# Output weights and the mixing stage's first attended rows loaded and split inside attention's last block

### Which function is being tuned?

```
w = softmax(mag, axis=-1)
out_r = einsum('bhnm,bhmd->bhnd', w, vr)        # attended rows, real part
out_i = einsum('bhnm,bhmd->bhnd', w, vi)        # and imaginary part
attn_r = out_r @ Wo_r.T + bo_r                  # output projection
attn_i = out_i @ Wo_i.T + bo_i
R = einsum('bnd,ned->bne', attn_r, int_Wr) - einsum('bnd,ned->bne', attn_i, int_Wi)
I = einsum('bnd,ned->bne', attn_r, int_Wi) + einsum('bnd,ned->bne', attn_i, int_Wr)
```

### Which lines change?

The mixing stage's buffers that outlive it (unit_0, head_hi, head_lo, top2_both) are allocated ahead of attention, and attention puts its own buffers into them: s_raw into unit_0, four of six weight pieces into head_hi, the keys kk into head_lo, the high halves of the values into top2_both. In attention's last block, when those are dead, the output weights are loaded into s_raw and split by ScalarE and GpSimd, and the first attended rows (rows 0 to 511 of the first vector, stored some blocks earlier) are loaded into w_stage and prod and split by ScalarE and VectorE. Mixing starts with the loads of the interaction weights.

```diff
-def attention_stage(nc, s_dram, w_qkv, b_qk, b_v, mask_dram, ident_dram, o_dram):
+def attention_stage(nc, s_dram, w_qkv, b_qk, b_v, mask_dram, ident_dram, o_dram, w_o, unit_0, head_hi, head_lo, top2_both):
+    QK_PIECES = 4
+    PARTS, COLS, EARLY = 2 * DT, 4 * P, 4
...
-        s_raw = sb("s_raw", [P, SLOTS, N * P], F32)
+        s_raw = unit_0[:].rearrange("p n c d -> p (n c) d")
...
+        def first_raw(i):
+
+            if i < EARLY:
+                return w_stage[:, i // 2, (i % 2) * COLS:(i % 2 + 1) * COLS]
+            return prod[:, i - EARLY]
... (SyncE)
-            for c in range(BT - 2, BT):
-                stores(c + BT, 1, c)
+            for i in range(PARTS):
+                sp.wait_ge(si_lo_made if i >= DT else sr_lo_made, LAST * DT + i % DT + 1)
+                sp.dma_start(s_raw[:, i], w_o[:, i]).then_inc(s_in[i], 16)
+            sp.wait_ge(w2_lo_made, PIECES)
+            for slot in range(2):
+                sp.wait_ge(o_stored[slot], 64 * (BT + COLS // P))
+            for i in range(EARLY):
+                sp.dma_start(first_raw(i), first_rows(i)).then_inc(w_in[i // 2], 16)
+            stores(LAST - 1, 1, BT - 2)
+            sp.wait_ge(reduced, 2 * LAST + 2)
+            for i in range(EARLY, PARTS):
+                sp.dma_start(first_raw(i), first_rows(i)).then_inc(first_o_in, 16)
+            stores(LAST, 1, BT - 1)
... (ScalarE)
+            def high_of_wo(i):
+                act.wait_ge(s_in[i], 16 * (LAST + 2))
+                act.wait_ge(proj_done, LAST * PROJ + QKB)
+                nc.scalar.copy(head_hi[:, i], s_raw[:, i]).then_inc(w_hi_made, 1)
+
+            def high_of_first(i):
+                act.wait_ge(s_done, (2 * LAST + 2) * G)
+                if i < EARLY:
+                    act.wait_ge(w_in[i // 2], 16 * (PIECES + 2))
+                else:
+                    act.wait_ge(first_o_in, 16 * (PARTS - EARLY))
+                nc.scalar.copy(head_lo[:, i], first_raw(i)).then_inc(first_hi_made, 1)
...
+                if ends:
+                    for i in range(PARTS):
+                        high_of_wo(i)
                 high_of_v(k, QKB)
                 root(k)
                 high_of_v(k, QKB + 1)
...
                 exponential(k)
+                if ends:
+                    high_of_first(0)
                 high_of_v(k, QKB + 2)
+                if ends:
+                    for i in range(1, EARLY):
+                        high_of_first(i)
                 high_of_v(k, QKB + 3)
...
             for h in range(HPP):
+                high_of_first(EARLY + h)
                 attended_out(LAST, HPP, h)
... (GpSimd)
             def body(k, ends=False):
-                if not ends:
+                if ends:
+                    for i in range(PARTS):
+                        low_of_wo(i)
+                else:
                     low_of_s(k + 1, 0)
                 for grp in range(4):
                     spread(k, grp)
... (VectorE)
             for grp in range(4):
                 low_of_wt(LAST, grp)
+            for i in range(PARTS):
+                low_of_first(i)
... (mixing stage, SyncE)
-            for i in range(PARTS):
-                load_wo(i)
-                load_o(0, i)
-            sp.dma_start(idx[:], ids).then_inc(ids_in, 16)
             for dt in range(DT):
                 load_wi(0, dt)
+            sp.dma_start(idx[:], ids).then_inc(ids_in, 16)
... (mixing stage, GpSimd)
-            for i in range(PARTS):
-                pool.wait_ge(wo_hi_made, i + 1)
-                low_part(nc.gpsimd, wo_lo[:, i // DT, i % DT], w_raw[:, i], wo_hi[:, i // DT, i % DT]
-                         ).then_inc(wo_lo_made, 1)
... (mixing stage, ScalarE)
-            for part in range(PARTS):
-                high_of_wo(part)
-                high_of_out(0, part)
... (mixing stage, VectorE)
-            for part in range(PARTS):
-                low_of_out(0, part)
... (mixing stage, TensorE)
-                    if dt == 0:
-                        pe.wait_ge(ot_lo_made, step * PARTS + ri * DT + et + 1)
-                        if step == 0:
-                            pe.wait_ge(wo_lo_made, ri * DT + et + 1)
+                    if dt == 0 and step:
+                        pe.wait_ge(ot_lo_made, (step - 1) * PARTS + ri * DT + et + 1)
```

More of the change, by code:

```diff
@@ L378, in attention_stage @@
     LAST = PASSES * BT - 1
+    QK_PIECES = 4
+    PARTS, COLS, EARLY = 2 * DT, 4 * P, 4
+    o_sb_at = nc.sbuf_base - (2 * DT * D // 2 + 8 * DT * D) * 4 - N * D * 2
     with ExitStack() as ctx:
@@ L385, in sem @@
             return ctx.enter_context(nc.semaphore(name))
-        w_hi, w_lo = sb("wq_hi", [P, PIECES, PN], F32R), sb("wq_lo", [P, PIECES, PN], F32R)
+        w_qk = [head_hi[:, part * PARTS:(part + 1) * PARTS].rearrange("p (i a) n -> p i (a n)", i=QK_PIECES)
+                for part in range(2)]
+        w_v = [sb("wv_hi", [P, PIECES - QK_PIECES, PN], F32R), sb("wv_lo", [P, PIECES - QK_PIECES, PN], F32R)]
         w_stage = sb("wq_stage", [P, 2, PN], F32)
-        s_raw = sb("s_raw", [P, SLOTS, N * P], F32)
+        s_raw = unit_0[:].rearrange("p n c d -> p (n c) d")
         s_hi, s_lo = sb("s_hi", [P, SLOTS, N * P], F32R), sb("s_lo", [P, SLOTS, N * P], F32R)
         qs = sb("qs", [P, PAIRS, 2, 2, G, P], F32R)
-        kk = sb("kk", [P, PAIRS, 2, 2, 2, G, P], F32R)
-        v_hi, v_lo = sb("v_hi", [P, G, HPP, 2, HD], F32R), sb("v_lo", [P, G, HPP, 2, HD], F32R)
+        kk = head_lo[:].rearrange("p (j l h x) (g c) -> p j l h x g c", j=PAIRS, l=2, h=2, g=G)
+        v_hi = top2_both[:].rearrange("p a (b h r d) -> p (a b) h r d", b=G // 2, h=HPP, r=2)
+        v_lo = sb("v_lo", [P, G, HPP, 2, HD], F32R)
         prod = sb("prod", [P, G, 4 * P], F32)
@@ L401, in attention_stage @@
         wt_hi, wt_lo = sb("wt_hi", [P, Q16, P], F32R), sb("wt_lo", [P, Q16, P], F32R)
-        o_sb = sb("o_sb", [P, 2, N, P], F32)
+        o_sb = nc.alloc_sbuf_tensor_at("o_sb", [P, 2, N, P], F32, offset=o_sb_at)
         bqk = sb("bqk", [P, 2, H], F32)
@@ L428, in attention_stage, with w_of @@
         o_stored = [sem("o_stored_0"), sem("o_stored_1")]
+        first_o_in, first_hi_made = sem("first_o_in"), sem("first_o_hi_made")
+        def w_of(part, i):
+            return w_qk[part][:, i] if i < QK_PIECES else w_v[part][:, i - QK_PIECES]
+        def first_raw(i):
+            if i < EARLY:
+                return w_stage[:, i // 2, (i % 2) * COLS:(i % 2 + 1) * COLS]
+            return prod[:, i - EARLY]
         def follows(k):
@@ L490, in loads, with first_rows @@
                     load_s(k, c, slot)
+            def first_rows(i):
+                ri, et = i // DT, i % DT
+                return o_dram[ri, 0, et * P:(et + 1) * P, 0:COLS]
             load_w(0, 0)
@@ L524, in high_of_w @@
                 act.wait_ge(w_in[i % 2], 16 * (i // 2 + 1))
-                nc.scalar.copy(w_hi[:, i], w_stage[:, i % 2]).then_inc(w_hi_made, 1)
+                nc.scalar.copy(w_of(0, i), w_stage[:, i % 2]).then_inc(w_hi_made, 1)
             def high_of_s(k, slot):
@@ L668, in split_w, with low_of_wo @@
                 pool.wait_ge(proj_done, (BT - 1) * PROJ + 2 * (i + 1))
-                nc.gpsimd.tensor_copy(w_hi[:, i], w_stage[:, i % 2]).then_inc(w2_hi_made, 1)
+                nc.gpsimd.tensor_copy(w_of(0, i), w_stage[:, i % 2]).then_inc(w2_hi_made, 1)
                 pool.wait_ge(w2_hi_made, i + 1)
-                low_part(nc.gpsimd, w_lo[:, i], w_stage[:, i % 2], w_hi[:, i]).then_inc(w2_lo_made, 1)
+                low_part(nc.gpsimd, w_of(1, i), w_stage[:, i % 2], w_of(0, i)).then_inc(w2_lo_made, 1)
+            def low_of_wo(i):
+                pool.wait_ge(w_hi_made, PIECES + i + 1)
+                low_part(nc.gpsimd, head_hi[:, PARTS + i], s_raw[:, i], head_hi[:, i])
             def body(k, ends=False):
-                if not ends:
+                if ends:
+                    for i in range(PARTS):
+                        low_of_wo(i)
+                else:
                     low_of_s(k + 1, 0)
@@ L699, in low_of_w @@
                 dve.wait_ge(w_hi_made, i + 1)
-                low_part(nc.vector, w_lo[:, i], w_stage[:, i % 2], w_hi[:, i]).then_inc(w_lo_made, 1)
+                low_part(nc.vector, w_of(1, i), w_stage[:, i % 2], w_of(0, i)).then_inc(w_lo_made, 1)
             def low_of_qk(k, i):
@@ L779, in weights, with low_of_first @@
                                         ALU.mult).then_inc(wts_made, 1)
+            def low_of_first(i):
+                dve.wait_ge(first_hi_made, i + 1)
+                low_part(nc.vector, head_lo[:, PARTS + i], first_raw(i), head_lo[:, i])
             def body(k, begins=False):
@@ L846, in project @@
                     cols = slice((2 * dt + 1 - is_q) * P, (2 * dt + 2 - is_q) * P)
-                    mm = mm3(nc, proj_ps[:, i % NPROJ], (w_hi[:, piece, cols], w_lo[:, piece, cols]),
+                    mm = mm3(nc, proj_ps[:, i % NPROJ], (w_of(0, piece)[:, cols], w_of(1, piece)[:, cols]),
```

(31 more changed lines are left out.)

### Where does the old version spend its time?

One profiled execution on the slowest core, in us unless ns is written; L12 is line 12 of the kernel. 1 busy time (PEld: TensorE's weight loads), 2 busy tenths in 40 slices (PEclk: granted clock), 3 DMA queues, 4 the chain that ended last, 5 costly groups with the idle time before them and its releaser, 6 DMA issues. The chain is left out here.

```text
span 3122.1 us, 44781 instructions
## 1 busy us (share of the span) xinstructions
PE 2974.7 (95%) x14416; PEld 2459.2 (79%) x14416; DVE 1447.2 (46%) x1716; ACT 1449.1 (46%) x2261; POOL 1302.3 (42%) x1020
## 2 busy tenths in 40 slices
PE   8999999999999999999799999999979999976997
PEld 6888888888888888888688888888867777753776
DVE  1004433102001443300466666667656676669994
ACT  3223645423223463632465665665644554442443
POOL 4444444444444444444333244231344554535220
PEclk9999999999999999999999999999989999988998
DMA  4333333533333233333422233222134434344330
GB/s 152 98 108 98 95 109 118 176 121 115 98 95 111 92 97 124 118 121 119 142 68 68 67 77 78 69 74 54 43 118 137 147 107 146 132 169 198 156 132 7
DMA packets 234463, 339.83 MB, mean 109 GB/s; under 512 B 20224, under 2 KB 127104, under 8 KB 230656
## 3 DMA queue, kind: packets, MB, share of 16 engines
q1 hardware_dynamic: 208576, 281.76, 29.0%
q10 hardware_dynamic: 24768, 56.73, 4.7%
q0 software_dynamic: 1024, 0.07, 0.1%
HBM read 265.08 MB, written 73.40 MB: 108 GB/s over the span
## 5 line engine op out<-in xcount | busy, mean ns | idle before, releaser
L45 POOL TENSOR_TENSOR w_lo<-w_raw,w_hi 128x512 fp32r<-128x512 f32 x548 | 714.6, 1307 | 793.1 <-ACT w_hi L181 792.8
L181 ACT CAST w_hi<-w_raw 128x512 fp32r<-128x512 f32 x548 | 339.4, 623 | 849.1 <-PE enc_mm L40 833.4
L38 PE MATMUL enc_mm<-x_hi,w_hi 128*128 128x512 f32 x1664 | 650.5, 391 | 13.1 <-DVE x_lo L45 12.4
L39 PE MATMUL enc_mm<-x_lo,w_hi 128*128 128x512 f32 x1664 | 648.4, 390 | 0.0
L40 PE MATMUL enc_mm<-x_hi,w_lo 128*128 128x512 f32 x1664 | 648.3, 390 | 0.0
L38 PEld LDWEIGHTS enc_mm<-x_hi,w_hi 128*128 128x128 f32 x1664 | 313.0, 188 | 79.7 <-DVE x_lo L45 12.9
L45 POOL TENSOR_TENSOR s_lo<-s_raw,s_hi 128x512 fp32r<-128x512 f32 x128 | 162.1, 1309 | 487.3 <-ACT s_hi L533 487.3
L39 PEld LDWEIGHTS enc_mm<-x_lo,w_hi 128*128 128x128 f32 x1664 | 313.1, 188 | 65.7 <-issue 1.0
L40 PEld LDWEIGHTS enc_mm<-x_hi,w_lo 128*128 128x128 f32 x1664 | 313.0, 188 | 65.3
L38 PE MATMUL proj_ps<-s_hi,wq_hi 128*128 128x512 f32 x512 | 208.0, 406 | 12.8 <-POOL s_lo L45 11.8
L40 PE MATMUL proj_ps<-s_hi,wq_lo 128*128 128x512 f32 x512 | 201.3, 393 | 0.0
(11 more groups left out here) (213 smaller groups left out, 6053.9 us busy)
## 6 DMA issues: line engine op xcount, KB each, us to landing
w_raw<-w_enc SPq DMA_DIRECT2D x548, 256.0 KB, 2.6
s_raw<-s_both SPq DMA_DIRECT2D x128, 256.0 KB, 3.7
s_both<-s_out ACTq DMA_DIRECT2D x64, 256.0 KB, 2.2
attended<-o_sb SPq DMA_DIRECT2D x128, 128.0 KB, 2.6
o_raw<-attended SPq DMA_DIRECT2D x64, 256.0 KB, 4.2
mixed<-ri_out ACTq DMA_DIRECT2D x32, 512.0 KB, 2.6
units<-mix_unit ACTq DMA_DIRECT2D x32, 512.0 KB, 5.3
unit<-units SPq DMA_DIRECT2D x8, 2048.0 KB, 8.3
```

The source lines that it names most:

```text
L38: nc.tensor.matmul(out, w_hi, x_hi, start=start, stop=False, **more)
L39: nc.tensor.matmul(out, w_hi, x_lo, start=False, stop=False, **more)
L45: return engine.tensor_tensor(lo, full, hi.bitcast(F32), ALU.subtract)
L181: nc.scalar.copy(w_hi[:, ch], w_raw[:, ch]).then_inc(w_hi_made, 1)
```

### What were the times without the change?

| what | value |
|---|---|
| time, median of 3 | 3124.16 us (3121.68 to 3124.28) |
| profiled execution, its own time | 3123.89 us |
| span of that execution | 3122.1 us |
| TensorE busy | 2974.7 us, 95% |
| VectorE / ScalarE / GpSimd busy | 1447.2 / 1449.1 / 1302.3 us |
| TensorE busy from 2262 to 2284 us | 21.00 of 22.00 us, granted clock 1.00 |
| TensorE busy from 2298 to 2322 us | 12.74 of 24.00 us, granted clock 0.65 |
| TensorE busy from 2322 to 2345 us | 18.72 of 23.00 us, granted clock 0.93 |

### What did the forecast say?

TensorE, busy 95% of the span, was taken to bound the kernel. Starting the first combine 14.0 us earlier gave 3124.2 - 14.0 = 3110.2 us; with 0 to 2 us allowed for attention, 3110.5 us was predicted, range 3106 to 3116.

### Faster or slower?

About level: a run takes 0.44% less time than it did.

The changed kernel takes 3110.30 us (median of 6 runs, 3107.41 to 3113.73) against 3124.22 us before (median of 6, 3121.68 to 3125.98): 13.9 us less, a ratio of 0.9956 with a 95% interval of 0.9943 to 0.9968. In the profiled executions the span fell from 3122.1 to 3108.9 us, 13.2 us.

A forecast was written before the change was run, and what follows sets the result against it.

The forecast's parts named there:

- The first combine was to start 14.0 us earlier: Mixing's head, GpSimd: first combine of the interaction weights starts near 2304.8 instead of 2318.86, 14.0 us earlier.
- The 24.0 us from the first combine to the first interaction product: Mixing's head: chain of combine, ScalarE's splits, bias evictions and VectorE's low halves keeps its length; first product near 2328.9.
- TensorE was to have time for its eight projections by then: Mixing's head: TensorE starts near 2301 and fits its eight groups in before the first interaction product near 2328.9.
- Mixing after that was to keep the shift: Rest of mixing, a dense TensorE stage: keeps the 14.0 us shift, giving 3110.2 us.
- Attention's last block was to pay 0 to 2 us: Attention's last block: new casts and low halves mostly fit idle gaps; 0 to 2 us allowed as their price.
- The rival: Attention's last block ends some 8 us later, TensorE's low clock takes the rest: 3131 us; slower was given 0.04.
- Both terms of that price: Attention's last block: ScalarE's eight casts, 5.0 us in all; GpSimd's eight operations, 10.1 us, ending near 2282.
- GpSimd was said to order that stretch: From TensorE's pause to the first interaction product at 2342.84: GpSimd's eight low halves hold its first combine until 2318.86.

### Why was the prediction right, and where it fell short?

The forecast was 3110.5 us in a range of 3106 to 3116; the kernel takes 3110.3. An agreement as close as 0.2 us is luck, as single executions of the changed kernel ran from 3107.4 to 3113.7 us. The main cause of the gain is that ScalarE begins to split the interaction weights 14.0 us earlier in the mixing stage, at 7.06 us instead of 21.05, because GpSimd no longer makes eight low halves of the output weights, and ScalarE no longer casts eight row tiles, ahead of it. With eight extra operations on GpSimd at that place (9.93 us), and all else as changed, the kernel took 3119.84 us, 9.8 us more than without them.

- The first combine was to start 14.0 us earlier, once the output weights' splits are gone: it moved from 18.29 to 4.32 us after the stage's start, 13.97 us. The first two loads were used 4.32 us after the stage's start, as before they were at 4.23 us (2304.80 - 2300.57).
- The 24.0 us from the first combine to the first interaction product were to keep their length: 23.98 us before, 24.03 us after.
- TensorE was to have time for its eight projections by then: yes, and with room. It started at 2299.54 instead of 2306.56 and still waited 1.53 and 1.81 us for VectorE on the way. TensorE's earlier start is not what gained the time: with the eight extra operations on GpSimd it started just as early, 0.04 us into the stage, and stood still for 10.18 us later.
- Mixing after that was to keep the shift: on the whole it did. From the first interaction product's third matmul to the last of the stage the profiled kernel took 451.7 us (2328.4 to 2780.1) against 448.6 us before (2343.4 to 2792.0), but a second profiled execution of the same kernel needed 448.0 us there, and three kernels that each altered one part of the change 448.9 to 455.0. So such a difference lies within the spread between executions, and no price of the change shows here.
- Attention's last block was to pay 0 to 2 us: nothing was paid; from ScalarE's activation ahead of the eight casts to mixing's first instruction it took 30.04 us, before 30.39. The rival, that the new work holds up softmax and mask products by some 8 us, did not come true: GpSimd begins the mask products 5.91 us after ScalarE's first value cast in both kernels (2282.34 - 2276.43 and 2283.08 - 2277.17). Both terms of that price were somewhat large: the eight casts took 4.25 us in a row instead of 5.0, and GpSimd was done at 2280.84 instead of 2282.
- GpSimd was said to order that stretch: this step fell short. GpSimd did come last before, by 4.66 us, but the step named one chain where there were two. With the output weights alone moved into attention, GpSimd could combine at 7.22 us into the stage, but ScalarE, still behind eight row casts that waited for loads, began its split at 16.36 us, and the kernel took 3119.24 us, a gain of 4.8. With the rows alone moved, GpSimd held the split until 17.15 us, because it still made the eight low halves first, and the kernel took 3120.32 us, a gain of 3.7. The parts add up to 8.5 us, the whole brought 14.0 on the same chip: each alone leaves the other chain standing. The sum came out because the change removes both.

### What carries over to other kernels?

Where a stage opens with a pause of its main engine, look for the last of the waits that end it, on every engine that its first evictions go through: here TensorE waited first for operands, but three PSUM banks later it would have waited anyway (10.18 us where GpSimd was kept busy and the first operands were ready), for an eviction that stood in ScalarE's program behind a split, which stood behind GpSimd. Two preparations of similar length ahead of one instruction have to move together. Moving the longer one brings only what separates them (4.7 us of the 14.0 that the split moved). Moving the shorter one brings only what the longer gains by running alone: here GpSimd's chain became 3.9 us shorter once the row casts, the row loads and VectorE's row halves were gone from beside it. Dead buffers and idle gaps of the stage before can take such preparations at no cost if the gap on each engine, not only on the main one, is measured first.

### What did the runs show of the hardware?

Small VectorE operations were stretched while GpSimd made its low halves. VectorE from 2262 to 2335 us in the changed kernel, a reduction and the two operations after it:

```profile
...
2274.28 2.29 DVE L810 TENSOR_REDUCE arai<-prod 128x64 f32<-128x2048 f32 x1
2276.60 0.58 DVE L823 TENSOR_TENSOR arai<-arai 128x128 f32<-128x128 f32 x1
2277.21 1.20 DVE L825 TENSOR_TENSOR mag<-arai 128x64 f32<-128x64 f32 x1
```

In the kernel that moves only the attended rows into attention, where GpSimd is idle at this point, VectorE from 2270 to 2300 us:

```profile
...
2274.47 2.29 DVE L800 TENSOR_REDUCE arai<-prod 128x64 f32<-128x2048 f32 x1
2276.79 0.29 DVE L813 TENSOR_TENSOR arai<-arai 128x128 f32<-128x128 f32 x1
2277.11 0.22 DVE L815 TENSOR_TENSOR mag<-arai 128x64 f32<-128x64 f32 x1
```

The reduction, with one input from SBUF, takes 2.29 us in both; the addition with two takes 1.20 us instead of 0.22, about what one GpSimd operation lasts (10.11 / 8 = 1.26 us). The Trainium skill, page "SBUF — State Buffer", section "SBUF: two separate sides", says that a VectorE operation with two SBUF inputs and a GpSimd operation that reads SBUF exclude each other for a whole instruction; the trace agrees. Recorded times can overlap a little even so: in the kernel before, VectorE and GpSimd made six low halves each at the same time, at 1.62 us an operation on both (9.70 / 6 and 9.72 / 6), where one takes 0.62 us on VectorE and 1.25 us on GpSimd with the other idle, 1.87 together. Here the delay cost next to nothing: ScalarE, which waits for this sum, loads the table of its square root meanwhile (1.28 us from 2277.03), and ran the square root 2.01 us after the value cast began (2278.44 - 2276.43), before 1.90 us.

The start of the projections is slow in both kernels. Before, TensorE's granted clock is 0.50 of full speed from 2304.80 to 2310.90 us, after a pause of 12.62 us. In the changed kernel it is 0.50, the 1.2 GHz level, from 2299.5 to 2304.8 us, after a pause of 6.34 us, although its matmuls follow each other without gaps, and 0.97 from 2304.8 to 2310.9. The rows of these two stretches in the changed kernel (from and to, us, the length, then busy time and count of TensorE, its weight loads, VectorE, ScalarE and GpSimd, then granted clock, DMA share and GB/s):

```profile
2299.50:2304.80 5.30, 5.26 (x12) 4.13 (x13) 0.00 (x0) 0.00 (x0) 1.11 (x3) 0.50 0.69 205
2304.80:2310.90 6.10, 6.10 (x28) 4.99 (x27) 1.42 (x3) 3.40 (x6) 4.93 (x5) 0.97 0.92 336
```

That this start costs nothing here follows from the two waits for VectorE behind it (1.53 and 1.81 us): TensorE was ahead of the chain in spite of it.
